# Linear attention: probability products as 64x64 tiles, own blocks masked and cross blocks copied

### What is the reference?

```python
def _phi(x):
    return jax.nn.elu(x) + 1.0

Q = _phi((x @ Wq).reshape(b, t, H, DH)).transpose(0, 2, 1, 3)
K = _phi((x @ Wk).reshape(b, t, H, DH)).transpose(0, 2, 1, 3)
V = (x @ Wv).reshape(b, t, H, DV).transpose(0, 2, 1, 3)
KV = jnp.einsum('bhti,bhtj->bhtij', K, V)
S = jnp.cumsum(KV, axis=2)
z = jnp.cumsum(K, axis=2)
num = jnp.einsum('bhti,bhtij->bhtj', Q, S)
den = jnp.maximum(jnp.einsum('bhti,bhti->bht', Q, z), EPS_DEN)[..., None]
out = (num / den).transpose(0, 2, 1, 3).reshape(b, t, H * DV)
return out @ Wo
```

### What does the change do?

Scores are computed as 64x64 blocks: the own blocks (keys and queries of the same 64 tokens) of all chunks stand together in each bank, then the cross blocks (early keys, late queries). The order of key halves within a chunk alternates by a swapped identity in the turning of the normalised rows. One VectorE instruction masks the own blocks of both heads, and one copies the cross blocks. The probability products contract over 64 keys; the block that is zero has no product. They are issued in two halves, so that row groups and banks don't meet: the first half ahead of the scores of the next pair, the second behind them, after a wait on the first.

```diff
-        probs = sb("probs", [P, 2, 2, NC, P])
+        own = sb("own", [P, 2, 2, NC, HEAD])
+        cross = sb("cross", [P, 2, 2, NC // 2, HEAD])
...
+        def early_key(c):
+
+            return c % 2
+
+        def early_row(c):
+
+            return c // NH
+
+        def half(i):
+            return slice(i * HEAD, (i + 1) * HEAD)
...
+            def by_keys(norm, c):
+
+                return swap if norm == "ln1" and early_key(c) != early_row(c) else ident
...
-                turn_out(b - 1, NP - 2)
+                earlier_chunks(b - 1, NP - 1)
+                attend(b - 1, NP - 1, 0)
+                turn_out(b - 1, NP - 2)
                 if late:
                     turn_rows(turn, "mlp_T", "ln2", turn.late)
-                earlier_chunks(b - 1, NP - 1)
-                attend(b - 1, NP - 1)
+                attend_last(b - 1, NP - 1)
...
             def scores(b, p):
...
-                    pe.wait_ge(masked, b * (2 * NP) + 2 * (p - 1) + 2)
-                for c in (0, 2, 1, 3):
-                    for h in ((0, 1), (1, 0))[c // NH]:
-                        t = queries_after(b, p, c, h)
-                        s, to = slice(c * P + h * HEAD, c * P + (h + 1) * HEAD), slice(h * HEAD, (h + 1) * HEAD)
+                    pe.wait_ge(masked, b * NP + p)
+                    pe.wait_ge(crossed, b * NP + p)
+                for c in range(NC):
+                    for h in (early_key(c), 1 - early_key(c)):
+                        s, to = slice(c * P + h * HEAD, c * P + (h + 1) * HEAD), half(h)
+                        late = slice(c * P + (1 - h) * HEAD, c * P + (2 - h) * HEAD)
                         for e in range(2):
-                            r = slice(e * HEAD, (e + 1) * HEAD)
-                            last = pe.matmul(sc[e][to, t], kT[r, p % 3, s], qT[r, p % 3, t], start=True, stop=True)
-                            if c == NC - 1 and h == 0:
-                                last.then_inc(scored, 1)
+                            r = half(e)
+                            last = pe.matmul(own_scores[to, e, c, :], kT[r, p % 3, s], qT[r, p % 3, s],
+                                             start=True, stop=True)
+                            if h == early_key(c):
+                                pe.matmul(cross_scores[to, e, c // 2, :], kT[r, p % 3, s], qT[r, p % 3, late],
+                                          start=True, stop=True)
+                last.then_inc(scored, 1)
...
-            def attend(b, p):
-
-                for e in range(2):
-                    pe.wait_ge(masked, b * (2 * NP) + 2 * p + e + 1)
-                    for c in range(NC):
-                        for h in range(2):
-                            r = slice(h * HEAD, (h + 1) * HEAD)
-                            last = pe.matmul(av_rows[r, e, c, 0:HEAD + 1], probs[:, p % 2, e, c, r],
-                                             v_aug[:, c, p, e, 0:HEAD + 1],
-                                             start=False, stop=(c == NC - 1), skip_group_check=True)
-                last.then_inc(av_filled, 1)
+            def attend(b, p, swapped):
+
+                pe.wait_ge(masked, b * NP + p + 1)
+                pe.wait_ge(crossed, b * NP + p + 1)
+
+                def product(c, e, kr, row, weights):
+                    return pe.matmul(av_rows[half(row), e, c, 0:HEAD + 1], weights, v_aug[half(kr), c, p, e, 0:HEAD + 1],
+                                     start=False, stop=(swapped == 1), skip_group_check=True)
+
+                for n in range(NC // 2):
+                    early = [(c, early_key(c), early_key(c) ^ swapped, early_row(c)) for c in (2 * n, 2 * n + 1)]
+                    for c, kr, e, row in early:
+                        product(c, e, kr, row, own[half(kr), p % 2, e, c, :])
+                    for c, kr, e, row in early:
+                        product(c, e, kr, 1 - row, cross[half(kr), p % 2, e, c // 2, :])
+                for c in (1, 0, 3, 2):
+                    kr = 1 - early_key(c)
+                    e = kr ^ swapped
+                    last = product(c, e, kr, 1 - early_row(c), own[half(kr), p % 2, e, c, :])
+                last.then_inc((half_filled, av_filled)[swapped], 1)
...
+                    if p > 0:
+                        earlier_chunks(b, p - 1)
+                        attend(b, p - 1, 0)
                     scores(b, p)
                     if late_turn:
                         turn_out(b, p - 2)
                     if p > 0:
-                        earlier_chunks(b, p - 1)
-
-                        attend(b, p - 1)
+
+                        pe.wait_ge(half_filled, b * NP + p)
+                        attend(b, p - 1, 1)
...
             def mask(b, p):
-                for e in range(2):
-                    dve.wait_ge(scored, b * (2 * NP) + 2 * p + e + 1)
-                    dve.tensor_tensor(probs[:, p % 2, e, :, :].rearrange("p (n m) t -> p n m t", n=2),
-                                      sc[e][:].rearrange("p (n m t) -> p n m t", n=2, t=P),
-                                      causal[:].unsqueeze(2).to_broadcast([P, 2, NC // 2, P]),
-                                      ALU.min).then_inc(masked, 1)
+                dve.wait_ge(scored, b * NP + p + 1)
+                dve.tensor_tensor(own[:, p % 2, :, :, :], own_scores,
+                                  causal[:].unsqueeze(1).unsqueeze(1).to_broadcast([P, 2, NC, HEAD]),
+                                  ALU.min).then_inc(masked, 1)
+                dve.tensor_copy(cross[:, p % 2, :, :, :], cross_scores).then_inc(crossed, 1)
```

More of the change, by code:

```diff
@@ L96, in token_parts @@
             return parts
-        ident = sb("ident", [P, P])
-        causal = sb("causal", [P, 2, P])
+        turns_and_swap = sb("turns_and_swap", [P, P + HEAD])
+        ident, swap = turns_and_swap[:, 0:P], turns_and_swap[:, HEAD:P + HEAD]
+        causal = sb("causal", [P, HEAD])
         neg_half = sb("neg_half", [P, NC])
@@ L165, in macaron_kernel @@
         pr_k, pr_q = bank("pr_k"), bank("pr_q")
-        sc = [bank("sc0"), bank("sc1")]
+        scs = ctx.enter_context(nc.psum_tensor("scs", [P, 2, 512], F32))
+        sc = [scs[:, 0, :], scs[:, 1, :]]
         avs = ctx.enter_context(nc.psum_tensor("avs", [P, 2, 512], F32))
         av = [avs[:, 0, :], avs[:, 1, :]]
-        v_banks = [sc[0][:], sc[1][:], *av]
+        v_banks = [*sc, *av]
         ks = bank("ks")
@@ L173, in macaron_kernel @@
         V_ACT = 3
-        tail_banks = [sc[0][:], sc[1][:], av[1], av[0]]
+        tail_banks = [*sc, av[1], av[0]]
         assert T == 512 and F <= NF * T
+        own_scores = scs[:, :, 0:NC * HEAD].rearrange("p e (c t) -> p e c t", c=NC)
+        cross_scores = scs[:, :, NC * HEAD:(NC + NC // 2) * HEAD].rearrange("p e (c t) -> p e c t", c=NC // 2)
         av_rows = avs[:, :, 0:NC * AUG].rearrange("p e (c n) -> p e c n", c=NC)
@@ L201, in macaron_kernel @@
         ones_set = sem("ones_set")
+        swap_set = sem("swap_set")
         w_hi_set = sem("w_hi_set")
@@ L233, in macaron_kernel @@
         masked = sem("masked")
+        crossed = sem("crossed")
         av_filled = sem("av_filled")
+        half_filled = sem("half_filled")
         den_max_set, rden_set = sem("den_max_set"), sem("rden_set")
@@ L304, in _ @@
         def _(pool):
-            pool.memset(ident[:], 0.0).then_inc(fills, 1)
-            pool.memset(causal[:, 0, :], LARGEST).then_inc(fills, 1)
+            pool.memset(ident, 0.0).then_inc(fills, 1)
+            pool.memset(causal[:], LARGEST).then_inc(fills, 1)
             pool.wait_ge(fills, 2)
-            pool.affine_select(out=ident[:], in_=ident[:], compare_op=ALU.not_equal, fill=1.0, base=0,
+            pool.affine_select(out=ident, in_=ident, compare_op=ALU.not_equal, fill=1.0, base=0,
                                pattern=[[-1, P]], channel_multiplier=1).then_inc(consts, 1)
[L311 to L314, removed]
+            for h in range(2):
+                pool.wait_ge(consts, h + 1)
+                pool.affine_select(out=causal[half(h), :], in_=causal[half(h), :], compare_op=ALU.is_ge, fill=0.0, base=0,
+                                   pattern=[[1, HEAD]], channel_multiplier=-1).then_inc(consts, 1)
             pool.wait_ge(consts, 3)
[L316 to L321, removed]
             pool.memset(neg_half[:], -0.5).then_inc(fills, 1)
+            pool.tensor_copy(turns_and_swap[:, P:P + HEAD], turns_and_swap[:, 0:HEAD]).then_inc(swap_set, 1)
             pool.memset(v_aug[:, :, :, :, HEAD:HEAD + 1], 1.0).then_inc(ones_set, 1)
@@ L412, in _ @@
             pe.wait_ge(w_sign_set, 1)
-            pe.transpose(avs[:, 0, 0:P], w_sign[:], ident[:]).then_inc(signT_filled, 1)
+            pe.transpose(avs[:, 0, 0:P], w_sign[:], ident).then_inc(signT_filled, 1)
             def mx_free(turn, name):
@@ L424, in turn_rows @@
                 for c in range(NC):
-                    last = pe.transpose(mx[:, c * P:(c + 1) * P], rows[norm][:, c * P:(c + 1) * P], ident[:])
```

(40 more changed lines are left out.)

### Where does the old version spend its time?

How to read it: one execution, slowest core, us unless ns; L and a number is a source line. 1 busy time by engine, 2 the same in 40 slices (tenths; PEclk the granted TensorE clock), 3 DMA queues, 4 the chain that set the end, 5 groups by cost and what they waited for, 6 DMA issues and landing times.

```text
span 536.6 us, 19177 instructions
## 1 busy us (share of the span) xinstructions
PE 514.2 (96%) x8294; PEld 432.7 (81%) x8294; DVE 408.0 (76%) x1105; ACT 328.8 (61%) x655; POOL 155.8 (29%) x176
## 2 busy tenths in 40 slices
PE   5899999999999999999999999999999999999997
PEld 4677778888888878888888888888888887887876
DVE  5789878697688876887778976879768885677754
ACT  4568565667556575566655765566755657556442
POOL 5105221234031430432204422223403142023322
PEclk9999999999999999999999999999999999999999
DMA  7000000000000000001000000000000000000101
GB/s 229 12 22 3 2 2 23 2 2 3 2 22 2 22 1 23 2 1 24 1 21 3 3 22 1 22 2 4 22 1 2 3 15 8 3 2 2 23 0 40
DMA packets 11906, 8.10 MB, mean 15 GB/s; under 512 B 1456, under 2 KB 11312, under 8 KB 11824
## 3 DMA queue, kind: packets, MB, share of 16 engines
q1 hardware_dynamic: 10992, 6.49, 4.5%
q10 hardware_dynamic: 832, 0.39, 0.3%
HBM read 4.79 MB, written 2.10 MB: 13 GB/s over the span
## 4 chain that ended last, share of the span: by engine, by line
PE 76%; DVE 17%; issue 3%; ACT 2%; POOL 1%; DMA 0%; DVEq 0%
PE avs L674 11%; PE sc L640 8%; PE pr_k L495 7%; PE pr_q L495 6%; PE mx L478 4%; PE sc L495 4%; PE ks L598 4%; PE avs L657 4%; PE avs L495 4%; PE pr_k L605 3%; PE ks L622 3%; DVE probs L1141 3%; PE mx L432 3%; PE mx L449 2%; PE mx L447 2%
## 5 line engine op out<-in xcount | busy, mean ns | idle before, releaser
L356 POOL TENSOR_TENSOR oT_lo<-oT,oT_hi 128x512 fp32r<-128x512 f32 x63 | 84.4, 1340 | 167.8 <-ACT oT L968 167.8
L1141 DVE TENSOR_TENSOR probs<-sc,causal 128x512 f32<-128x512 f32 x128 | 82.1, 683 | 7.5 <-PE sc L640 7.0
L674 PE MATMUL avs<-v_aug,probs 128*64 128x65 f32 x2048 | 73.8, 225 | 0.0
L1125 DVE SCALAR_TENSOR_TENSOR qT<-e_q,r_q 128x512 f32<-128x512 f32 x64 | 44.5, 695 | 33.7 <-ACT r_q L943 33.7
L674 PEld LDWEIGHTS avs<-v_aug,probs 128*64 128x64 f32 x2048 | 64.9, 138 | 4.4
L1125 DVE SCALAR_TENSOR_TENSOR kT<-e_k,r_k 128x512 f32<-128x512 f32 x64 | 44.2, 690 | 27.9 <-ACT r_k L936 27.9
L942 ACT ACTIVATE e_q<-pr_q 128x512 f32<-128x512 f32 x64 | 38.4, 600 | 34.6 <-PE pr_q L495 34.6
L640 PE MATMUL sc<-qT,kT 64*64 64x128 f32 (+1 forms) x2048 | 59.3, 253 | 0.0
L640 PEld LDWEIGHTS sc<-qT,kT 64*64 64x64 f32 x2048 | 48.7, 133 | 12.2 <-issue 11.9
L954 ACT ACTIVATE k_rows<-pr_k 128x384 f32<-128x384 f32 x64 | 31.5, 492 | 33.4 <-PE pr_k L605 33.4
L960 ACT ACTIVATE state<-ks 128x65 f32<-128x65 f32 x64 | 14.5, 227 | 58.0 <-PE ks L622 57.4
(11 more groups left out here) (237 smaller groups left out, 1183.7 us busy)
## 6 DMA issues: line engine op xcount, KB each, us to landing
x_in<-in_L_attn_x SPq DMA_DIRECT2D x15, 64.0 KB, 2.4
x_in<-in_L_attn_x SPq DMA_DIRECT2D x7, 128.0 KB, 2.1
out<-x SPq DMA_DIRECT2D x7, 128.0 KB, 2.3
out<-x SPq DMA_DIRECT2D x14, 64.0 KB, 2.6
w_raw<-in_L_attn_Wv SPq DMA_DIRECT2D x1, 512.0 KB, 5.0
w_raw<-in_L_attn_Wk SPq DMA_DIRECT2D x1, 512.0 KB, 5.6
w_raw<-in_L_attn_Wq SPq DMA_DIRECT2D x1, 512.0 KB, 6.4
wo_raw<-in_L_attn_Wo SPq DMA_DIRECT2D x1, 512.0 KB, 6.3
```

What stands on the lines that cost most here:

```text
L356: pool.tensor_tensor(oT_lo[:, p, :], oT[:, p % 2, :], oT_hi[:, p, :].bitcast(F32), ALU.subtract) \
L674: last = pe.matmul(av_rows[r, e, c, 0:HEAD + 1], probs[:, p % 2, e, c, r], v_aug[:, c, p, e, 0:HEAD + 1], start=False, stop=(c == NC - 1), ...
L1125: dve.scalar_tensor_tensor(to[:, p % 3, :], e[:], 1.0, r[:], ALU.min, ALU.add).then_inc(phi_set, 1)
L1141: dve.tensor_tensor(probs[:, p % 2, e, :, :].rearrange("p (n m) t -> p n m t", n=2), sc[e][:].rearrange("p (n m t) -> p n m t", n=2, t=P), ...
```

### How fast was the old version?

| | |
|---|---|
| median of 3 runs | 538.97 us (538.96 to 539.94) |
| profiled execution | 538.83 us, span 536.6 us |
| TensorE products, busy | 514.2 us (96%), 8294 records |
| TensorE weight loads, busy | 432.7 us (81%) |
| VectorE busy | 408.0 us (76%), 1105 instructions |
| ScalarE busy | 328.8 us (61%) |
| chain that ended last | PE 76%, DVE 17%, issue 3%, ACT 2% |
| probability products (L674) | 2048 records, 73.8 us busy |
| scores (L640) | 2048 records, 1152 of 128 columns (59.3 us busy) and 896 of 64 columns (48.8 us) |
| mask (L1141) | 128 instructions, 82.1 us busy |
| TensorE idle before L605 (key transposes), on kT from VectorE | 8.0 us |

### What happened to the run time?

The edit cost 2.6% of the run time.

The changed kernel takes 553.61 us (553.01 to 554.73, 4 runs) against 539.01 us for the kernel before on the same chip: 1.0261 times as long, 95% interval 1.0246 to 1.0276.

A forecast was written before the change was run, and what follows sets the result against it. TensorE was taken to bound the kernel: 539.0 - 6.4 (net 0.10 us over 64 pairs) - 2 (first steps) + 1 (tile shapes) - 1 (kT waits), about 531 us, range 521 to 542.

The forecast's parts named there:

- TensorE bounds the kernel, the sum is made by stretches on it: Whole kernel: TensorE busy 514.2 of 536.6 us, clock granted in full; gains and losses counted from stretch start to start.
- The probability products as 64x64 tiles gain 0.20 us a pair: Ordinary step: 48 records at 15 to 19 ns, dropping the zero half, take 0.78 us instead of 0.98.
- The scores lose 0.10 us by half again as many records: Ordinary step: same columns in more records, each with a weight load, take 0.82 us instead of 0.72.
- The eight first steps gain 0.2 us each: Steps with 128 columns in every score: scores gain 0.2 us instead of losing, another 2 us in all.
- VectorE is shortened by 0.3 us a pair and off the path; the extra wait lies behind the scores and costs nothing; 1 us of the waits on kT comes back: VectorE's two 683 ns mask passes become one plus a half-size copy; of 8.0 us kT waits, 1 us may return.
- The split of the last pair of a sequence costs 1 us by changes of tile shape: Around the split last pair of each batch: tile shape changes cost some 1 us; other such changes only move.
- The way to the other side: 64x64 records cost 19 ns or more: scores and probability products 0.92 us each, +0.14 us a pair, about 547; slower 0.16.

### Why was the prediction wrong?

Main cause: the changed kernel is 14.6 us slower (553.61 against 539.01 us) because the new order puts the scores behind the state products and the first half of the probability products. VectorE masks, and then normalises, 0.8 us later in TensorE's step, and TensorE now waits for what comes behind the mask. Its waits for other engines grew by 12.9 us: on kT (the keys, from VectorE) from 8.0 to 11.5 us, on the running state by 2.9, on the normalised output rows by 3.3, on oT (the turned outputs, from ScalarE) by 1.5, on geluT (the activations of the MLP, from ScalarE) by 1.7. With VectorE's copy of the cross blocks cut to one column of 64 and TensorE's program untouched the kernel took 546.37 us. The old kernel with only the state products moved ahead of the scores took 545.32 us against 540.12; given the whole new order, with its 128x64 tiles, it showed the same six waits, 13.6 us more than before.

- **TensorE bounds the kernel, the sum is made by stretches on it.** Right as a start. Its busy time stayed (514.2 and 513.8 us), and for that reason could not show the loss: waits were added.
- **The probability products as 64x64 tiles gain 0.20 us a pair.** Right in direction, too large: 0.98 us became 0.91 in an ordinary step.
- **The scores lose 0.10 us by half again as many records.** Right in direction: 0.72 became 0.76 us. That records have a price of their own is shown by the old kernel with its scores cut into 64 columns: 549.85 us against 540.12, with the same columns streamed.
- **The eight first steps gain 0.2 us each.** 0.08 us: 1.04 became 0.96. The products together gained about 3.4 us where 8.4 were forecast.
- **VectorE is shortened by 0.3 us a pair and off the path; the extra wait lies behind the scores and costs nothing; 1 us of the waits on kT comes back.** This is the step that failed. VectorE's work did shrink (408.0 to 390.7 us), and the wait between the halves is hidden: exposed by putting the scores first again, it cost 0.27 us a step. But the place of the scores, which hides it, was taken as free. With the scores put back ahead of both halves inside a sequence, and tiles and masks as in the changed kernel, the waits on the state, the output rows and oT vanished, that on kT fell to 3.7 us (the longer steps may have a part in that), and the kernel took 549.1 us in spite of the exposed wait. The prediction asked how long VectorE is busy, not how much of TensorE's work stands between the scores and the first work that needs VectorE's results. At a boundary of two sequences this was 3.04 us before (1.54 of products, 1.50 of projections), and VectorE was done 2.78 us after the scores, 0.26 us early. After the change TensorE would be ready 2.18 us after the start of the last score product, and VectorE, shortened as it is, is done after 2.35 us; TensorE stood still for 0.32 us. Two moves take the time away there: the scores stand later, and the state products of the last pair, which write the banks that VectorE normalises from, come ahead of the turned outputs.
- **The split of the last pair of a sequence costs 1 us by changes of tile shape.** The changes did not cost it: from the first to the last of these products and turnings a boundary takes 2.39 us (391.69 to 394.08), where it took 2.56 (378.58 to 381.14). What was missed is six waits of 0.3 us on geluT, 1.7 us in all. They stayed (1.8 us) when only the order inside the sequence was put back, and the old kernel with only its state products moved, without the split, has none. That the split makes them is read from this; taking out the split alone was not tried.
- **The way to the other side.** It named 547 us if 64x64 records cost 19 ns or more in both kinds. In the probability products they did (0.91 us for 48), in the scores a record took about 16 ns (0.76 us for 48). The time went to that side and further, by the waits.

Of the 23 us between forecast and time, 5 us are products that gained less than forecast, and 13.9 us are waits on other engines: 12.9 us more, where 1 us less was forecast.

Two smaller parts remain. TensorE stood idle for 3.3 us in all, in single moments of up to 1.0 us, with nothing in the profile that it waited for. Moments of 0.4 to 1.5 us of this kind stand only in the kernels with 23,414 instructions (82 instruction loads of 16 KB), in all three near the same times (47, 57 and 315 to 324 us); those with 19,177 (66 loads) show none, and the one with 21,481 (75 loads) has two of 0.2 and 0.3 us. That a late instruction load makes them was not tried and stays open. The Trainium skill, page "Runtime: NRT & Kernel Launch", section "Instruction fetch mechanics", says that the sequencer fetches blocks of 16 KiB, 256 instructions, by its own DMA queue and that crossing a block is mostly hidden. The 82 loads for 1.34 MB here agree with the block size; whether a crossing was hidden or not, no run here shows. Second, in the profiled execution of the changed kernel the granted clock was 0.57 from 14.5 to 17.0 us, and the first keys times values, at 23.25 us before, start at 24.55, 1.3 us later. It is no part of the change: in the kernel with the scores put back ahead, with the same tiles, they start at 23.44 us. Of the 1.3 us, 0.35 is a longer first wait on kT (0.51 against 0.16) and already stands in the waits, so 0.95 is left. Sum: -3.4 + 12.9 + 3.3 + 0.95 = 13.8 us of the 15.3 by which the profiled span is longer; the other 1.5 us are not assigned.

### What carries over to other kernels?

Before work of the bounding engine is moved ahead of what feeds another engine, write down for each product of that other engine how much of the bounding engine's work lies between the feed and the first work that waits for the product, be it a use or a buffer that must come free, and compare it with the whole serial chain in between. 0.3 us to spare did not survive a move of 0.8 us, whatever the busy shares said. And count records as well as columns: cutting float32 score products of 128 columns in two cost 0.13 us a step with the same columns, and probability products over half the contraction took 0.91 us and not half of 0.98, being 48 records in place of 32.

### What was not expected of the hardware?

- The price of a change of tile shape. With state products and probability products in turn as 64x64, 128x64, 64x64, 128x64, the old kernel in the new order took 2.93 us for the products of an ordinary step against 2.61 with two changes fewer: 0.16 us each, if nothing else in that order costs, where 0.1 had been read from the gap ahead of the scores. The Trainium skill, page "TensorEngine Tiling (Array Packing)", section "Tiling Modes", says that changing the tiling mode drains TensorE, while different tiles can load weights and multiply in parallel. The trace agrees in that the changes have a price, 0.32 us for two.
- The clock early in the program. The windows of the granted clock (window, total, PE busy, clock, DMA share, GB/s) of the kernel before and of the changed one:

```profile
14.90:17.10 2.20, 2.20 (x11) 1.00 0.01 2
```

```profile
14.50:15.50 1.00, 1.00 (x4) 0.50 0.24 57
14.50:17.00 2.50, 2.50 (x9) 0.57 0.11 27
```

In the changed kernel TensorE ran at 0.50, that is 1.2 of 2.4 GHz, over the first value projections, after it had stood idle for 1.5 us on the normalised rows. The kernel before stood idle as long in its profiled execution and kept the full clock; in other executions of it the mean clock was 0.995 to 0.997 and the time 540.1 to 540.8 us, against 538.8 to 539.1 us at 0.998 to 1.0. A difference of 1.3 us between two single profiles of these kernels can be this alone.
